# Products with V issued for two slots at a time, and normalised by one operation

**Profiler page.** How to read it: one execution, slowest core, us unless ns; L and a number is a source line. 1 busy time by engine, 2 the same in 40 slices (tenths; PEclk the granted TensorE clock), 3 DMA queues, 4 the chain that set the end, 5 groups by cost and what they waited for, 6 DMA issues and landing times.

```text
span 1802.5 us, 47831 instructions
## 1 busy us (share of the span) xinstructions
PE 1699.2 (94%) x15312; PEld 1216.5 (67%) x15312; DVE 1328.3 (74%) x3964; ACT 1114.8 (62%) x2955; POOL 354.9 (20%) x498
## 2 busy tenths in 40 slices
PE   7999999999999999999999999999999999974666
PEld 6677777777777777777777777777777777652222
DVE  5677777777676767777777767777777766775998
ACT  2566666666666656666666666666666666652655
POOL 1011111111111111211111111112111111113554
PEclk9999999999999999999999999999999999997987
DMA  4000101010101001010101000010101010012765
GB/s 164 25 25 30 42 25 42 21 48 25 48 25 44 18 27 48 20 42 25 49 25 48 25 33 31 25 49 25 37 25 48 25 48 13 25 48 76 234 231 198
DMA packets 48659, 93.00 MB, mean 52 GB/s; under 512 B 4512, under 2 KB 4512, under 8 KB 48416
## 3 DMA queue, kind: packets, MB, share of 16 engines
q1 hardware_dynamic: 48416, 89.93, 14.9%
HBM read 56.37 MB, written 33.55 MB: 50 GB/s over the span
## 4 chain that ended last, share of the span: by engine, by line
PE 86%; DVE 7%; issue 5%; ACT 1%; DMA 0%; POOL 0%; DVEq 0%; SPq 0%; POOLq 0%; ACTq 0%
PE bank L964 21%; PE bank L886 13%; PE bank L888 13%; PE bank L887 13%; PE bank L951 11%; PE bank L981 11%; DVE probs_t L833 2%; DVE probs_t L838 2%; PE bank L968 2%; PE bank L897 1%; PE bank L1033 1%; DVE probs L738 1%; DMA probs<-in_L_attn_wk_dram 0%; DVE xt_lo L633 0%; DVE v L843 0%
## 5 line engine op out<-in xcount | busy, mean ns | idle before, releaser
L557 ACT ACTIVATE probs<-probs,neg_max 128x384 f32<-128x384 f32 (+1 forms) x1024 | 609.2, 597 | 69.7 <-DVE neg_max L738 65.9
L738 DVE CUSTOM_DVE_ANT_0 probs<-bank,mask 128x384 f32<-128x384 f32 (+1 forms) x1024 | 510.1, 535 | 81.7 <-PE bank L951 81.1
L543 ACT COPY probs_t<-bank 128x384 f32<-128x384 f32 (+1 forms) x512 | 238.2, 465 | 477.8 <-PE bank L964 477.2
L964 PE MATMUL bank<-ident,probs 128*128 128x128 f32 x2944 | 439.0, 284 | 12.1 <-issue 7.0
L964 PEld LDWEIGHTS bank<-ident,probs 128*128 128x128 f32 x2944 | 315.2, 142 | 189.4 <-issue 119.6
L724 DVE COPY probs_t<-bank 128x384 f32<-128x384 f32 (+2 forms) x512 | 311.1, 608 | 75.2 <-PE bank L964 65.5
L455 POOL COPY spread<-inv_sum 128x128 f32<-128x128 f32 x256 | 74.6, 291 | 922.2 <-DVE inv_sum L728 606.7
L951 PE MATMUL bank<-keys_t,queries_t 32*128 32x384 f32 (+2 forms) x2304 | 232.9, 483 | 0.8 <-DVE v L642 0.8
L981 PE MATMUL bank<-probs_t,v 128*32 128x128 f32 x5888 | 215.3, 278 | 9.3 <-issue 5.2
L981 PEld LDWEIGHTS bank<-probs_t,v 128*32 128x32 f32 x5888 | 146.4, 110 | 97.8 <-issue 91.8
L557 ACT ACTIVATION_READ_ACCUMULATOR probs<-probs,neg_max 128x1 f32 x1024 | 192.4, 188 | 0.0
(11 more groups left out here) (103 smaller groups left out, 2437.6 us busy)
## 6 DMA issues: line engine op xcount, KB each, us to landing
x_in<-in_L_attn_x_dram SPq DMA_DIRECT2D x16, 1024.0 KB, 5.4
x_res<-in_L_attn_x_dram SPq DMA_DIRECT2D x64, 256.0 KB, 2.6
out_dram<-x_res SPq DMA_DIRECT2D x64, 256.0 KB, 2.1
out_dram<-v SPq DMA_DIRECT2D x32, 512.0 KB, 3.0
x_in<-out_dram SPq DMA_DIRECT2D x16, 512.0 KB, 3.8
probs<-out_dram SPq DMA_DIRECT2D x16, 512.0 KB, 3.7
probs<-in_L_attn_wk_dram SPq DMA_DIRECT2D x1, 1024.0 KB, 8.3
probs_t<-in_L_attn_wv_dram SPq DMA_DIRECT2D x1, 1024.0 KB, 10.8
```

The source lines that it names most:

```text
L543: nc.scalar.copy(probs_t[:, parity, h * WIN + keys[0] * P:h * WIN + keys[1] * P], t_bank[0][:, keys[0] * P:keys[1] * P]).then_inc(out_even, 1)
L557: nc.scalar.activation(probs[:, j, cols], probs[:, j, cols], ACT.Exp, bias=neg_max[:, j:j + 1], scale=-1.0, accum_out=row_sum[:, j:j + 1]) ...
L738: nc.vector.tensor_tensor_reduce(out=probs[:, j, cols], in0=scores[h][:, cols], in1=mask[:, cols], scale=-SCALE, scalar=FAR, op0=ALU.add, ...
L964: last = nc.tensor.transpose(t_bank[h % 2][:, j * P:(j + 1) * P], probs[:, parity * HG + h, j * P:(j + 1) * P], ident[:, :])
```

**Timings so far.**

| | before |
|---|---|
| time, median of 3 runs | 1804.55 us (1802.77 to 1805.08) |
| the profiled execution's own time | 1804.29 us |
| its span | 1802.5 us |
| TensorE busy | 1699.2 us (94%) |
| VectorE busy | 1328.3 us (74%) |
| ScalarE busy | 1114.8 us (62%) |
| GpSimd busy | 354.9 us (20%) |
| chain that ended last, TensorE's share | 86% |
| chain, line 981 (products with V) | 11% |
| 300 to 1500 us: TensorE busy | 1191.67 of 1200 us, clock 1.00 |

**Task.**

```python
x = x + attn(layernorm(x), wq, bq, wk, bk, wv, bv, wo, bo)
x = x + ffn(layernorm(x), weight, bias)

# attn, per head:
scores = einsum('bhqd,bhkd->bhqk', q, k) * 32 ** -0.5
scores = scores + (0 where |i - j| <= 128, else -inf)
out = einsum('bhqk,bhkd->bhqd', softmax(scores), v)
return out @ wo.T + bo

# ffn
q_weight = sign(weight) * (abs(weight) > 0.5 * mean(abs(weight)))
q_input = clip(round(x / i_scale), -128, 127)
return einsum('bsk,ok->bso', q_input, q_weight) * w_scale * i_scale + bias
```

**Modification.** TensorE's `attend` runs only at the end of even slots, for the two slots before, one behind the other. `normalise` runs once for both, with 256 columns, and `att_done` counts pairs; the wait for it stands only before the first of the two.

```diff
--- before.py
+++ after.py
@@ -558,7 +558,7 @@
                                          accum_out=row_sum[:, j:j + 1]).then_inc(exp_done, 1)
 
             def att_split(b, parity, u_before):
-                act.wait_ge(att_done, (b + 1) * GROUPS)
+                act.wait_ge(att_done, (b + 1) * (GROUPS // 2))
                 act.wait_ge(unit_done, u_before)
                 act.wait_ge(att_low, b)
                 nc.scalar.copy(att_hi[:, :, :], att[:, parity, :, :]).then_inc(att_high, 1)
@@ -739,11 +739,13 @@
                                                scalar=FAR, op0=ALU.add, op1=ALU.min,
                                                accum_out=neg_max[:, j:j + 1]).then_inc(max_done, 1)
 
-            def normalise(n, parity, g, block_parity):
-                dve.wait_ge(pv_done, n + 1)
-                dve.wait_ge(out_odd, (n + 1) * 2)
-                nc.vector.tensor_tensor(att[:, block_parity, g, :], o_bank[:, g * P:(g + 1) * P],
-                                        probs_t[:, parity, HG * WIN:PT_W], ALU.mult).then_inc(att_done, 1)
+            def normalise(n, g, block_parity):
+
+                dve.wait_ge(pv_done, n)
+                dve.wait_ge(out_odd, n * 2)
+                nc.vector.tensor_tensor(att[:, block_parity, g:g + 2, :],
+                                        o_bank[:, g * P:(g + 2) * P].rearrange("p (g r) -> p g r", g=2),
+                                        probs_t[:, :, HG * WIN:PT_W], ALU.mult).then_inc(att_done, 1)
 
             def step(c, half, first, last, phase):
                 us = units(c, first, last)
@@ -784,8 +786,8 @@
                             finish_out(q, half, c * CB - 1 + q, u)
                         elif t == s and kind in "VW":
                             finish(kind, i, u, hi_no, 1 - half, c + 1)
-                    if has_previous:
-                        normalise(n - 1, 1 - parity, (s - 1) % GROUPS, ((s - 1) // GROUPS) % 2)
+                    if has_previous and parity == 0:
+                        normalise(n, (s - 2) % GROUPS, ((s - 2) // GROUPS) % 2)
 
                 dve.wait_ge(x1_done, c * CB + CB - 1)
                 lo = 1 if first else 0
@@ -797,7 +799,7 @@
             copy_odd(last_slot, 1, 1, END)
             invert(last_slot, 1)
             copy_odd(last_slot, 1, 3, END)
-            normalise(last_slot, 1, GROUPS - 1, 1)
+            normalise(last_slot + 1, GROUPS - 2, 1)
             last_unit = UNIT0 + (CHUNKS - 1) * len(FULL) + len(step_units(False, True))
             finish_out(0, 0, BLOCKS - 1, last_unit)
             x1_stats(0, 0, BLOCKS - 1, last_unit)
@@ -969,12 +971,13 @@
                                                spread[:, parity, :, :].rearrange("p h d -> p (h d)"), ident[:, :])
                 last.then_inc(turned, 1)
 
-            def attend(n, parity, q, g, half, keys):
+            def attend(n, parity, q, g, half, keys, pairs_before=None):
 
                 slots, _ = window(q, half, keys)
                 pe.wait_ge(out_even, (n + 1) * 2)
                 pe.wait_ge(out_odd, (n + 1) * 2)
-                pe.wait_ge(att_done, n)
+                if parity == 0:
+                    pe.wait_ge(att_done, pairs_before)
                 for j, k in slots:
                     for h in range(HG):
                         col = g * P + h * DH
@@ -989,10 +992,7 @@
                 for s in range(SLOTS):
                     n, parity, q, g = c * SLOTS + s, s % 2, s // GROUPS, s % GROUPS
                     has_previous = not (first and s == 0)
-                    if s > 0:
-                        q1, g1, half1 = (s - 1) // GROUPS, (s - 1) % GROUPS, half
-                    else:
-                        q1, g1, half1 = CB - 1, GROUPS - 1, 1 - half
+                    q2, half2 = ((s - 2) // GROUPS, half) if s > 0 else (CB - 1, 1 - half)
                     keys, keys_before = seen(phase, s), seen(phase, s - 1)
                     if has_previous:
                         turn(n - 1, 1 - parity, 0, keys_before)
@@ -1007,13 +1007,15 @@
                     for t, kind, i, u, _ in us:
                         if t == s and kind != "X":
                             unit(kind, i, u, c * CB - 1 + q, c + 1)
-                    if has_previous:
-                        attend(n - 1, 1 - parity, q1, g1, half1, keys_before)
+                    if has_previous and parity == 0:
+                        attend(n - 2, 0, q2, (s - 2) % GROUPS, half2, keys_before, c * (SLOTS // 2) + s // 2 - 1)
+                        attend(n - 1, 1, q2, (s - 1) % GROUPS, half2, keys_before)
 
             steps(pe, step)
             last_slot = BLOCKS * GROUPS - 1
             for h in range(HG):
                 turn(last_slot, 1, h, END)
+            attend(last_slot - 1, 0, CB - 1, GROUPS - 2, 1, END, BLOCKS * GROUPS // 2 - 1)
             attend(last_slot, 1, CB - 1, GROUPS - 1, 1, END)
             unit("O", 0, UNIT0 + (CHUNKS - 1) * len(FULL) + len(step_units(False, True)), BLOCKS - 1, None)
 
```

**Estimate beforehand.** The prediction took TensorE to set the pace, with VectorE and ScalarE close behind. From 1804.5 us it took off 32 us for saved mode changes and added 29 us of waits: 1802 us, between 1786 and 1817 us.

**Effect.** Slower: a run takes 0.8% more time than it did.

| | before | after |
|---|---|---|
| time, median | 1803.66 us | 1817.83 us |
| lowest to highest | 1801.19 to 1805.08 | 1816.59 to 1818.94 |
| span of the profiled execution | 1802.5 us | 1817.1 us |
| TensorE busy | 1699.2 us (94%) | 1685.9 us (93%) |
| chain that ended last, TensorE's share | 86% | 74% |

The kernel became slower: the ratio is 1.008, with a 95% interval of 1.0062 to 1.0097. TensorE is busy 13 us less and the kernel takes 14 us more.

A forecast was written before the change was run, and what follows sets the result against it.

The forecast's parts named there:

- TensorE sets the pace: Steady stretch: TensorE is busy almost without a pause, a slot takes 6.12 us; VectorE and ScalarE follow with little slack.
- one change of mode a pair is saved: Products with V of two slots back to back: one of two fixed parts, 0.16 us each, goes; no product is removed.
- The saving: Each pair of slots: 0.16 + 0.09 = 0.25 us saved; over 128 pairs, 32 us.
- the multiply is off the path: VectorE's larger multiply, 256 columns for twice 128, was said to be off the path.
- the size of the waits: Waits where products with V no longer cover the other engines: together 1.8 us a chunk, 29 us over 16 chunks.
- the waits ahead of the transposes of x: TensorE waits for bank 7 behind VectorE's copy of V0 and ScalarE's copy of Q3: 0.4 us each.
- the forecast's own sum: Transposes of x behind V0: bank 7 free near 865.4, reached at 864.50 + 0.54 = 865.04, a wait of 0.4 us.
- The wait in slot 12: Fourth head's transposes: TensorE there at 821.7, VectorE's copy releases them near 822.3, a wait of 0.6 us.
- The three slots behind the split of `att`: TensorE waits about 0.12 us in each of these three slots for ScalarE.
- The rival that was named: 0.09 us before products stays, further odd slots wait for ScalarE's exponentials: gain 20, loss 36, 1820 us; no separate chance given.

**Why the prediction was wrong.**

The main cause of the outcome: at the end of odd slots TensorE's products with V had covered the time in which the other engines work off the slot before. Moved away, they left waits that cost 3.45 us in a chunk of 100 us, and what the pairing saves there is 2.4 us. With the products put back in slots 1, 3 and 11 alone, ahead of the three longest waits, the kernel took 1793.7 us, faster than before the change (1805.0 us on that chip); with all eight pairs back to back it took 1817.8 us, beside 1803.7 us before. With all eight pairs kept and VectorE's statistics moved out of slot 11, whose work slot 12 waits for, it took 1807.1 us beside 1805.6 us.

The prediction said 1802 us, 29 us of waits against 32 us of gain. Step by step:

- That TensorE sets the pace, and that one change of mode a pair is saved, was right. The saving, put at 0.25 us a pair, measured 0.30 us: 0.13 us in the products (0.16 us had been forecast), 0.09 us in their start behind the unit's last product (as forecast), and 0.07 us, not forecast, in the transposes that now follow directly on the unit (0.74 us to the scores instead of 0.81 us). The Trainium skill's page "TensorEngine Tiling (Array Packing)", under "Key Properties", says that "Changing tiling mode (not just tile) drains the TensorE". The trace agrees: behind a unit, the load for the first transpose starts together with the unit's last product (both at 1399.44 us in the trace after), while the load for products with V starts after 0.35 us in which no load runs.
- That the multiply is off the path was right: with products with V back in every slot and only the one multiply for two kept, the kernel took 1805.2 us, beside 1805.0 us before the change.
- The step that failed is the size of the waits, 1.8 us a chunk where 3.45 us were measured, and in it above all the waits ahead of the transposes of x, put at 0.4 us in slots 2 and 4. They measured 0.84 and 0.82 us. The row that the forecast was read from, VectorE's copy of V0 at 864.62 us, belongs to the first block of a sequence, where a query sees two blocks of keys and the exponentials and maxima are shorter. There the copy started 0.12 us after the products with V (864.50 us), and in a chunk of that kind the wait came out at 0.5 us. In the blocks with three blocks of keys, which are most, it starts 0.57 us after them (1363.63 and 1363.06 us), and TensorE's transposes of exponentials take 0.71 us (the forecast had 0.54 us for four; they took 0.49 us). With these rows the forecast's own sum gives 0.6 us: bank 7 free near 1364.4 us, its 0.1 us for the release included, and the transposes of x reached at 1363.77 us. Of the other 0.2 us, 0.16 us are savings that a wait swallows: TensorE starts slot 4 sooner by 0.09 us and gets through its first transposes faster by 0.07 us, only to wait there, while the forecast had booked its gain at every pair. The last 0.05 us are in the transposes of x themselves, which took 0.58 us to the scores behind a wait and 0.53 us in slot 3.
- The wait in slot 12, put at 0.6 us, measured 0.96 us in chunk 13. VectorE's copy was timed nearly rightly for that chunk: it starts 2.09 us into the slot, against 2.0 us in the forecast. What was missed is that GpSimd's spreading of the reciprocals comes behind it, some 0.2 us more, and that TensorE gets to the fourth head's transposes 2.0 us into the slot, not 2.1 us. In chunk 7, which ends a sequence and from which the forecast had read its rows, the copy started 2.46 us into the slot and the wait measured 1.35 us.
- The three slots behind the split of `att` (6, 10 and 14), put at 0.12 us each without a row, lost 0.44, 0.25 and 0.13 us. ScalarE's part is 0.23 us in slot 6, 0.06 us in slot 10 and 0.03 us in slot 14; GpSimd's, some 0.18 us in slots 6 and 10, had not been counted at all. The split's second half runs on GpSimd for 1.27 us, and the spreading that TensorE needs stands behind it in GpSimd's queue.
- The last chunk became 3.4 us longer and had not been looked at apart. Its longest wait, for GpSimd's spread reciprocals, went from 2.62 to 3.73 us; what cost the rest stays open.

The rival that was named, 1820 us by waits for exponentials in further odd slots, came near the time but not by its cause: the waits lie with bank 7, the copies of transposes and the spread reciprocals.

A sum of two large terms that nearly cancel, 32 and 29 us, was also trusted too far. By an estimate from the traces the gain was 128 x 0.30 = 38 us and some 3.4 us at turns of the loop, and the measured loss of 14 us then means waits of about 56 us, nearly twice the forecast.

**What to carry to other kernels.**

Work of the bottleneck engine is at the same time the cover under which the others catch up. Before grouping such work, list for each place that loses its cover what the next instruction needs, who makes it and when. Group only where that is early enough: the kernel with five pairs of eight took 11 us less than before here (in the traces half of it at the turns of the loop), that with all eight 14 us more.

Read the slack in the shape that occurs most often, not in the one that happens to stand in the window looked at. A saving ahead of a wait is no saving: TensorE only comes to the wait sooner. Where gain and loss nearly cancel, the parts can still be worth taking one by one.

**What the runs showed beside.**

At the two turns of the loop between 300 and 1500 us TensorE stands idle for some time with no other engine as the cause, and in both kernels its clock is lower for a while behind them. The granted clock was 1.00 up to there; in the 8 us from 1048 us on, after 1.86 us of such idling, its mean was 0.79, so a part of them passed at the lower of its two levels (1.2 GHz) and the rest at 2.4 GHz. The same stretch before, from 1042 us on, also has 0.79. Busy time in stretches of the changed kernel (the columns are the stretch, its length, busy us of each engine with the number of instructions, granted clock, DMA share and GB/s), and the row of the gap:

```profile
1040.00:1048.00 8.00, 6.69 (x89) 5.34 (x81) 6.16 (x19) 4.16 (x11) 0.29 (x1) 1.00 0.25 73
1048.00:1056.00 8.00, 7.45 (x61) 5.70 (x65) 3.42 (x11) 3.88 (x11) 1.53 (x2) 0.79 0.02 5
1056.00:1064.00 8.00, 7.40 (x88) 5.91 (x79) 4.40 (x14) 5.19 (x14) 1.21 (x2) 1.00 0.01 3
...
1361.00:1369.00 8.00, 7.64 (x89) 5.95 (x89) 4.90 (x16) 4.74 (x13) 1.40 (x3) 1.00 0.07 25
1374.00:1382.00 8.00, 7.37 (x87) 5.48 (x86) 5.52 (x17) 4.16 (x11) 1.51 (x2) 1.00 0.01 3
```

```profile
1048.55 1.03 PE L966 MATMUL bank<-ident,probs 128*128 128x128 f32 x6 [1.86 <-issue]
```

The waits of 0.63 us in slots 2 and 4, once a chunk, were followed by no such fall: the last two rows hold such a wait near their start (it ends at 1361.4 and 1375.0 us), and the granted clock is 1.00 in both.

The fall does not come at every turn. With the products put back in slots 1, 3 and 11, the idling was 1.60 and 1.70 us, and the clock stayed at 1.00:

```profile
636.00:644.00 8.00, 7.10 (x90) 5.36 (x90) 3.24 (x11) 4.27 (x11) 1.54 (x2) 1.00 0.03 7
1031.50:1039.50 8.00, 7.50 (x93) 5.76 (x94) 3.44 (x12) 4.26 (x11) 1.54 (x2) 1.00 0.02 6
```

The stretch from slot 15 to slot 2 of the next chunk shows what a turn costs beside the same stretch without one. The two turns together cost 11.5 us in the trace before and 10.0 us in that with products with V in every slot; in the five traces of kernels without products at the end of slot 15 they cost 5.7 to 8.1 us. So a part of the difference between two kernels here can lie at the turns. Each figure is from one trace, and whether the placing of the products brings it about was not shown.
